# Three layer norms: centred by a matmul, variance, root and spreading by chunks of 512 tokens

## What was changed

The mean matmul becomes a matmul with identity less mean, which is now formed on GpSimd ahead of everything, so that the centred values appear in PSUM. ScalarE squares them from there, and copies them to `hT`. Variance, root, reciprocal, placement, spreading and scaling go by chunks of 512 tokens, each chunk with a bank of its own, interleaved by one chunk. ScalarE takes a first root at the start of the block.

```diff
+                pool.wait_ge(consts_set, 7)
+                pool.tensor_tensor(gcn_w[:, 3, :], ident[:, :], mean_w[:, :], ALU.subtract).then_inc(consts_set, 1)
...
                 @block.tensor
                 def _(pe):
+                    def variance(c):
+                        pe.wait_ge(squared, c + 1)
+                        for i in range(4 * c, 4 * c + 4):
+                            ins = pe.matmul(spread_bank(c)[:, i % 4:i % 4 + 1], tile(squares, i), mean_w[:, 0:1], start=True, stop=True)
+                        ins.then_inc(var_done, 1)
+
+                    def spread(c):
+                        pe.wait_ge(placed, c + 1)
+                        pe.matmul(spread_bank(c)[:, :], ones[:, :], rstd_d[:, 4 * c:4 * c + 4, :].rearrange("p t d -> p (t d)"),
+                                  start=True, stop=True).then_inc(rstd_spread, 1)
+
                     for c in range(NC):
-                        pe.matmul(bank[c][:, :], mean_w[:, :], chunk(xT, c), start=True, stop=True).then_inc(mean_done, 1)
...
+                        pe.matmul(bank[c][:, :], gcn_w[:, 3, :], chunk(xT, c), start=True, stop=True).then_inc(centred, 1)
+                    variance(0)
+                    for c in range(1, NC):
+                        variance(c)
+                        spread(c - 1)
+                    spread(NC - 1)
 
                 @block.scalar
                 def _(act):
-                    for c in range(NC):
+                    def square(c):
                         act.wait_ge(centred, c + 1)
-                        act.activation(chunk(squares, c), chunk(hT, c), ACT.Square).then_inc(squared, 1)
-                    act.wait_ge(var_done, 1)
-                    act.activation(std[:, :], bank[4][:, 0:NT], ACT.Sqrt, bias=eps[:, 0:1]).then_inc(std_done, 1)
+                        act.activation(chunk(squares, c), bank[c][:, :], ACT.Square).then_inc(squared, 1)
+                        act.copy(chunk(hT, c), bank[c][:, :]).then_inc(moved, 1)
+
+                    def root(c):
+                        act.wait_ge(var_done, c + 1)
+                        act.activation(std[:, 4 * c:4 * c + 4], spread_bank(c)[:, 0:4], ACT.Sqrt, bias=eps[:, 0:1]).then_inc(std_done, 1)
+
+                    act.activation(first_root[:, :], eps[:, 0:1], ACT.Sqrt)
+                    square(0)
+                    for c in range(1, NC):
+                        square(c)
+                        root(c - 1)
+                    root(NC - 1)
 
                 @block.vector
                 def _(dve):
-                    for c in range(NC):
-                        dve.wait_ge(mean_done, c + 1)
-                        dve.tensor_tensor(chunk(hT, c), chunk(xT, c), bank[c][:, :], ALU.subtract).then_inc(centred, 1)
...
+                    def place(c):
+                        four = slice(4 * c, 4 * c + 4)
+                        dve.wait_ge(std_done, c + 1)
+                        dve.reciprocal(rstd[:, four], std[:, four]).then_inc(inverted, 1)
+                        dve.wait_ge(inverted, c + 1)
+                        for i in range(4 * c, 4 * c + 4):
+                            ins = dve.tensor_scalar(rstd_d[:, i, :], ident[:, :], rstd[:, i:i + 1], None, ALU.mult)
+                        ins.then_inc(placed, 1)
+
+                    def scale(c):
                         dve.wait_ge(rstd_spread, c + 1)
-                        dve.tensor_tensor(chunk(hT, c), chunk(hT, c), bank[c][:, :], ALU.mult)
+                        dve.wait_ge(moved, c + 1)
+                        dve.tensor_tensor(chunk(hT, c), chunk(hT, c), spread_bank(c)[:, :], ALU.mult)
+
+                    place(0)
+                    for c in range(1, NC):
+                        place(c)
+                        scale(c - 1)
+                    scale(NC - 1)
```

More of the change, by code:

```diff
@@ L162, in layer_norm, with spread_bank @@
                 rstd_d = sb(f"rstd_d_{tag}", [P, NT, P], scope=st)
-                mean_done, centred, squared, var_done, std_done, inverted, placed, rstd_spread = (
-                    sem(f"{k}_{tag}", st) for k in ("mean_done", "centred", "squared", "var_done", "std_done",
-                                                    "inverted", "placed", "rstd_spread"))
+                first_root = sb(f"first_root_{tag}", [P, 1], scope=st)
+                centred, squared, moved, var_done, std_done, inverted, placed, rstd_spread = (
+                    sem(f"{k}_{tag}", st) for k in ("centred", "squared", "moved", "var_done", "std_done", "inverted", "placed",
+                                                    "rstd_spread"))
+                def spread_bank(c):
+                    return bank[4 + c]
                 @block.sync
@@ L181, in _ @@
-                    for c in range(NC):
-                        pe.wait_ge(placed, c + 1)
-                        pe.matmul(bank[c][:, :], ones[:, :], rstd_d[:, 4 * c:4 * c + 4, :].rearrange("p t d -> p (t d)"),
-                                  start=True, stop=True).then_inc(rstd_spread, 1)
+                    def variance(c):
[3 more added lines that the diff above has]
+                        ins.then_inc(var_done, 1)
@@ L207, in _ @@
-                    for c in range(NC):
-                        dve.wait_ge(rstd_spread, c + 1)
-                        dve.tensor_tensor(chunk(hT, c), chunk(hT, c), bank[c][:, :], ALU.mult)
+                    def place(c):
[6 more added lines that the diff above has]
+                        ins.then_inc(placed, 1)
@@ L241, in build @@
                         sem(k, s1) for k in ("l0_wl", "wa_done", "wa_copied", "h_turned", "h_copied", "hw_done", "hw_copied", "split"))
-                    raw_in, centre_set, cw_done = (sem(k, s1) for k in ("gcn_raw_in", "centre_set", "cw_done"))
+                    raw_in, cw_done = (sem(k, s1) for k in ("gcn_raw_in", "cw_done"))
                     @block.sync
@@ L277, in _ @@
                         pe.wait_ge(raw_in, 16 * 5)
-                        pe.wait_ge(centre_set, 1)
                         for k in range(3):
@@ L284, in _ @@
                     def _(dve):
-                        dve.tensor_tensor(gcn_w[:, 3, :], ident[:, :], mean_w[:, :], ALU.subtract).then_inc(centre_set, 1)
                         dve.wait_ge(wa_done, 1)
```

## What the kernel has to compute

```python
# x: 2048 tokens x 128 features, float32
x = x + _L0_gnn_ref(_layernorm(x, axis=-1), adj, adj, ...)      # norm "l0g"
x = x + _L0_ffn_ref(_layernorm(x, axis=-1)[None], ...)[0]       # norm "l0f"
...
x = x + _L2_ffn_ref(_layernorm(x, axis=-1)[None], ...)[0]       # norm "l2f"
...
```

## The kernel as it stood

| | |
|---|---|
| median of 3 runs | 3871.07 us (3867.27 to 3876.24) |
| profiled execution, its own time | 3873.75 us |
| its span | 3872.1 us |
| TensorE matmul busy | 3044.4 us (79%) |
| TensorE weight load busy | 2310.0 us (60%) |
| VectorE busy | 1958.1 us (51%) |
| ScalarE busy | 1448.5 us (37%) |
| GpSimd busy | 2079.9 us (54%) |
| granted TensorE clock, mean | 0.885 |

### One profiled run, no edit

How to read it: one execution, slowest core, us unless ns; L and a number is a source line. 1 busy time by engine, 2 the same in 40 slices (tenths; PEclk the granted TensorE clock), 3 DMA queues, 4 the chain that set the end, 5 groups by cost and what they waited for, 6 DMA issues and landing times. The chain is left out here.

```text
span 3872.1 us, 53285 instructions
## 1 busy us (share of the span) xinstructions
PE 3044.4 (79%) x16470; PEld 2310.0 (60%) x16471; DVE 1958.1 (51%) x7499; ACT 1448.5 (37%) x4400; POOL 2079.9 (54%) x2268
## 2 busy tenths in 40 slices
PE   8799568487799778878777877887787787778777
PEld 3343354256355567676676666666666676667666
DVE  6755413667133565455455455545455545554553
ACT  0266112110042344444444443444444444444443
POOL 0000111213100777777777777777777777777774
PEclk8999789669899889889899888988998988898899
DMA  4221025035523433333333333333333333333332
GB/s 146 97 87 44 19 92 173 25 90 171 194 78 104 131 104 106 105 106 105 106 106 105 106 106 105 106 107 106 106 106 105 105 107 107 106 105 105 106 106 73
DMA packets 198370, 403.39 MB, mean 104 GB/s; under 512 B 43707, under 2 KB 92867, under 8 KB 195524
## 3 DMA queue, kind: packets, MB, share of 16 engines
q0 software_dynamic: 103424, 279.19, 25.0%
q1 hardware_dynamic: 73924, 111.32, 8.7%
q10 hardware_dynamic: 20736, 9.45, 0.9%
HBM read 392.84 MB, written 6.95 MB: 103 GB/s over the span
## 5 line engine op out<-in xcount | busy, mean ns | idle before, releaser
L1750 POOL DMA_INDIRECT table_rows<-in_tables,row_i x2048 | 1945.9, 950 | 674.1 <-issue 619.2
L2131 PE MATMUL psum<-pick_diag,table_rows 128*128 128x128 f32 x4096 | 833.3, 287 | 53.9 <-DMA table_rows<-in_tables,row_i 53.7
L2133 PE MATMUL psum<-table_rows,pick_diag 128*128 128x128 f32 x4096 | 824.5, 284 | 0.0
L2131 PEld LDWEIGHTS psum<-pick_diag,table_rows 128*128 128x128 f32 x4096 | 660.2, 203 | 61.9 <-DMA table_rows<-in_tables,row_i 61.8
L2133 PEld LDWEIGHTS psum<-table_rows,pick_diag 128*128 128x128 f32 x4096 | 655.9, 202 | 0.0
L2202 ACT ACTIVATE pick_diag<-ident,w 128x128 f32<-128x128 f32 x2064 | 630.2, 390 | 0.7 <-PEq L1851 0.7
L2154 PE MATMUL psum<-ring,kv 128*128 128x128 f32 x2238 | 434.2, 375 | 220.5 <-ACT ring L2211 220.5
L2154 PEld LDWEIGHTS psum<-ring,kv 128*128 128x128 f32 x2238 | 403.8, 280 | 253.9 <-ACT ring L2211 253.9
L2261 DVE TENSOR_TENSOR r<-r 128x1 f32<-128x1 f32 x123 | 19.7, 160 | 863.4 <-PE psum L2157 863.4
L2119 PE MATMUL psum<-kv,ring 128*128 128x512 f32 (+3 forms) x648 | 275.5, 557 | 81.7 <-ACT kv L2196 69.7
L2149 PE MATMUL psum<-ident,ring 128*128 128x128 f32 x1119 | 166.8, 286 | 155.7 <-ACT ring L2211 154.0
(11 more groups left out here) (524 smaller groups left out, 4555.0 us busy)
## 6 DMA issues: line engine op xcount, KB each, us to landing
ring<-in_adjT SPq DMA_DIRECT2D x80, 1024.0 KB, 5.2
table_rows<-in_tables,row_i POOLq DMA_INDIRECT x2048, 2.8
ring<-in_fff_w ACTq DMA_DIRECT2D x144, 64.0 KB, 2.2
ring<-in_fff_w SPq DMA_DIRECT2D x144, 64.0 KB, 2.2
ring<-in_fff_w POOLq DMA_DIRECT2D x96, 64.0 KB, 2.7
ew<-in_moe_w SPq DMA_DIRECT2D x8, 514.0 KB, 3.9
l_ew<-in_l_ew SPq DMA_DIRECT2D x1, 1536.0 KB
h_scat<-zero SPq DMA_DIRECT2D x1, 1280.0 KB, 5.3
```

The source lines that it names most:

```text
L1750: pool.indirect_dma_start(rows[:, t % SLOTS, k, :], None, io["tables"], bass.IndirectOffsetOnAxis(ap=row_i[:, t % (2 * SLOTS), k:k + 1], a ...
L2131: pe.matmul(bank[4][:, 2 * KEYS:2 * KEYS + P], rows[:, slot, k, 0:P], diag[:, c % 2, k, :], start=(k == 0), stop=(k == TOP - 1))
L2133: ins = pe.matmul(bank[4][:, 2 * KEYS + P:2 * KEYS + 2 * P], diag[:, c % 2, k, :], rows[:, slot, k, P:2 * P], start=False, stop=(k == TOP ...
```

## Expected

Each norm was taken as its own stage, its last scaling releasing the next, with little to win. About 0.7 us a norm, 2 us in all, gave 3869 us, range 3862 to 3876.

## On the chip

The edit hardly moved the run time (+0.48%).

The changed kernel takes 3890.01 us (median of 5 runs, 3885.89 to 3891.78) where the kernel before takes 3871.07. The ratio is 1.0048, with a 95% interval of 1.0035 to 1.0061: it is about 19 us slower. The profiled execution took 3890.01 us, and its span is 3888.4 us.

What follows compares the result with a forecast made beforehand.

Steps and rivals of the forecast that it cites:

- the old mix of TensorE's clock levels: In the second norm, spreading would end near 15.8 us after the norm's start, where it was 15.7: no gain.
- if the spreading runs at the higher one: In each norm, all spreading at the higher clock level would win some 1.5 to 2 us.
- if gaps hold it lower: Gaps in the interleaved part hold TensorE at its lower level; each norm ends 1 to 2 us later, kernel 3875 us.
- the forecast of 2 us in all: Over the three norms, gain shared between the clock cases: about 0.7 us a norm, 2 us in all.
- What is won there reaches the end: Each norm is its own stage whose last scaling releases the next, so time won there shortens the whole kernel.
- The first spreading: In the second norm, it starts near 7.8 us instead of 10.4, but that 2.6 us is mostly given back.
- The spreading of four chunks at the higher level: In a norm, spreading four chunks at TensorE's higher clock level takes about 3.4 us instead of 5.3.
- The early table load: The early table load in the norms is hidden, as before; no size given.

## Looking back

### Why the prediction was wrong

**The main cause, which the prediction put at nothing.** It took the kernel outside the norms as fixed and forecast 3869 us, 3862 to 3876; the kernel took 3890.01. But the change also moves one 128x128 subtraction (identity less mean) from VectorE to GpSimd, to the start of the program, and most of GpSimd's later indirect DMAs then take longer. A gather of the last layer went from 950 to 961 ns. There are 2048 of them, GpSimd issues them one after the other and paces that stage, and the stage grew by 22.6 us. With the subtraction put on VectorE and all else of the change kept, the kernel took 3868.62 us (ratio 0.9996, 0.9986 to 1.0006). With the move of the subtraction to GpSimd as the only difference from the kernel before, it took 3892.07 us (ratio 1.0059, 1.0043 to 1.0076). Together these show that the whole loss is that one instruction, and not the norms. The step that failed was the unwritten one, that an instruction of 0.44 us, run while the kernel waits for its input, costs nothing because it is off the path.

**What of the subtraction matters.** Its place in the order of GpSimd's work, and not that the program holds it. The same tile made by a memset and an affine select cost nothing (3871.28 us, ratio 1.0004), so one more early instruction is not enough by itself. The subtraction placed after 256 gathers cost nothing (3870.11 us), nor behind the first 16 indirect scatters (3871.69 us). Just ahead of those scatters it made them and 16 indirect DMAs of a later sort slower (977 instead of 969 ns, 1083 instead of 1074), but the gathers not (950 ns). Just ahead of the two IOTAs (instructions that write running numbers) that stand before those scatters it made scatters, sort, a later group of 16 reads (957 instead of 951) and the gathers (960 ns) slower again, and the kernel took 3892.45 us. That version also waited for a semaphore and raised it, as the change does; the two differences were not run apart, but they add no instruction to the trace, and a wait between the memset and the affine select cost nothing. One more group of 16 indirect DMAs shows no difference in any run (980 to 1006 ns where a gather takes 959 to 961, 977 to 1000 where it takes 950 or 951). A state of GpSimd that depends on the order of its first operations would fit all of this; no run shows it directly, and what it would be stays open. It is not the count of GpSimd's instructions, which is the same in two traces with gathers of 960 ns and in two with 950 or 951. That a load of GpSimd's library of operations was missing in the changed program is not it either, since the changed kernel with the load put back still took 3893.11 us.

**The norms: the size hung on the clock.** The prediction said that chunking wins nothing at the old mix of TensorE's clock levels, 1.5 to 2 us a norm if the spreading runs at the higher one, and 1 to 2 us less than nothing if gaps hold it lower. The steady case is the second norm. It took 14.38 to 14.51 us in the three traces with the new norms, at a granted clock of 0.89 to 0.90, and 16.08 to 16.43 us in seven of the eight with the old ones, at 0.79 to 0.80. From its first spreading on TensorE was granted 1.00 in the changed kernel instead of 0.73, so some 1.9 us are won as the higher level was said to bring. The first and the third norm vary with the execution, whatever the kernel: the third took 12.93 to 17.10 us with the new form and 15.62 to 17.32 with the old. At the lower level the new one was no better (19.48 us at 0.74 for the first norm, where the old took 19.59 at 0.74). The gaps inside the norm don't decide the level by themselves, as the prediction had it: TensorE's idle time before the first spreading was 0.58 us both where a chunk was then spread in 1.12 us and where it took 2.07. What does decide it stays open. In the profiled executions of the two kernels the three norms together took 52.43 us before and 43.72 after, but the old ones took 48.39 to 52.68 in eight traces and the new ones 43.72, 47.12 and 51.09 in three. So those 8.71 us overstate the gain, and the forecast of 2 us in all can't be judged from them.

**"What is won there reaches the end": the second step that failed.** Right behind the second and the third norm stand 32 small matmuls. They took 3.71 us in the kernel before, and 5.23 and 5.04 after the change, though they are the same instructions on inputs of the same shape. In every trace with the old norms each of them took about 256 ns; in every one with the new norms the longest took 361 to 363, and the granted clock of that stretch in the changed kernel was 0.70 and 0.72 instead of 1.00. So where TensorE spread at its higher level inside the second norm, it was at its lower one for part of the time right behind it, and most of the 1.9 us went again (1.52 us in the profiled executions of the two kernels). Over the whole kernel nothing clear of noise is left: with the subtraction on VectorE the ratio was 0.9996, and its interval holds 1. That this kernel's 3868.62 us lie so near the forecast 3869 is partly luck, since the prediction had neither the larger gain inside the second norm nor the loss behind it. The stretches behind the three norms, up to the gathers, grew by 3.72 us in all. The 0.87 us of this that are not those matmuls show nothing, since with the subtraction on VectorE the first two of these stretches were 2.89 and 4.15 us shorter than before.

**Smaller terms.** The first spreading was said to start near 7.8 us after the norm's start, and came at 7.39. The spreading of four chunks at the higher level was put at 3.4 us, and took 4.4 (1.10 to 1.13 each). The early table load is hidden, as said: in the second norm it and the first root end at 438.62 us, and the first square starts at 439.25.

### What to carry to other kernels

Where thousands of indirect DMAs from GpSimd pace a stage, a few nanoseconds of each are worth more than a whole layer norm, so look at the mean of one before and after any change to what GpSimd runs, however early and short. Put a two-input elementwise operation on VectorE, or build the tile from kinds that GpSimd runs already, as the memset and the affine select did here; if it has to be on GpSimd, try it behind the IOTAs and the first indirect DMA. And when the time moves far from where the diff acts, set the same stretches of both traces side by side first: one group of instructions with an equal count and another mean gave the place away here. Before a gain of a few microseconds in a short stage is believed, look at that stage in several executions, and at what stands right behind it.

### What the runs showed of the hardware

An indirect DMA of 128 rows took GpSimd 942 ns at the shortest (median 947) in the last layer of the kernel before, plus 0.30 us to the next. This cost depends on what GpSimd ran before: with one TENSOR_TENSOR of 128x128 float32 as an early operation, the shortest was 947, the median 953, and the mean 961 instead of 950, up to the last gather 3.8 ms later, while one run of it after 256 gathers changed nothing (950). The scatters and the sort's 16 moved by a like amount (969 to 977, 1075 to 1082 ns), and so did a later memset of 128x128 (201 to 205 ns). A cause inside GpSimd was not shown. The Trainium skill, Advanced Engine Details and Errata, section Sequencer Memory, gives GpSimd's cores an instruction cache of 16 KB in lines of 256 bytes; whether what lies in it is the state seen here, no run shows.

The subtraction itself took 0.44 us on GpSimd and 0.29 us on VectorE. The Trainium skill, GPSIMD Engine Reference, section Engine selection, calls GpSimd about 2 times slower for two-input operations; here it was 1.5 times, and what it did to later work cost far more than the instruction.
